# DLRM tower on one core: result stored as rows turned on TensorE, gathered groups and the last two chunks reordered, idle transposes at the start

## Chip, cores and metric

One NeuronCore of a Trainium2 chip (trn2) runs the whole program. The metric is the device time of one execution in microseconds (us); the time given for the kernel is the median of its runs.

## What is computed

For each of 512 samples, 27 embedding rows of 128 floats are looked up (one per table), all 351 pairwise dot products of the 27 rows are formed, 16 dense values are appended, and a small network (367 to 512 to 256 to 1, with biases and ReLU) gives one number per sample.

```python
e = jnp.stack([tbl_f[ids[:, f]] for f in range(27)], axis=1)      # 512 x 27 x 128
dot = jnp.einsum('bnd,bmd->bnm', e, e)
z = dot.reshape(512, 27 * 27)[:, [i * 27 + j for j in range(1, 27) for i in range(j)]]
h = jnp.concatenate([z, dense_ctx], axis=1)
h = jnp.maximum(h @ W_top1 + b_top1, 0.0)
h = jnp.maximum(h @ W_top2 + b_top2, 0.0)
y = h @ W_top3
```

All of it is fp32. The output `out` is 512 x 1.

## The kernel before

**Two ways to fetch a row.** The 12 smallest tables (about 1000 rows each, `WHOLE`) are loaded whole by SyncE's DMA queue, split in a high and a low part (`table_hi` on ScalarE, `table_lo` on VectorE, L460), and multiplied on TensorE with one-hot matrices made from the ids (VectorE L468 makes six of eight row blocks, ScalarE L528 and L534 two). One table is two plan steps of 8 matmuls of 512 columns each (L323); its product, which is already the transposed rows of all 512 samples, is copied to `rows_t` by ScalarE (L505). The other 15 features are gathered by GpSimd with 60 indirect DMAs (L296, 15 for each of four chunks of 128 samples), four features to a group (the last group of a chunk has three). TensorE turns each group with transposes (L336), and ScalarE or VectorE copies it to `rows_t` (`copy_group`, L248). GROUPS number 0 to 15, four to a chunk.

**Per chunk of 128 samples:** `fill` (four steps, 128 small matmuls, L353) forms the pair products in `prod_ps`; `pack` flips them with two VectorE transposes (L420), closes the ring (L424) and copies them to `packed` (VectorE two quads, ScalarE two, L402); `tiles` turns `packed` on TensorE (L365) and ScalarE copies it to `packed_t` (L550); `layer1` is 24 matmuls (L378) whose results VectorE (L438) and ScalarE (L558) turn into `h1_sb`; `layer2` is 8 matmuls (L390) and then two VectorE instructions (L444, L446), which leave one column of `y_sb` and signal `y_made`.

**What sets the order.** The string `ORDER` (L34) is written by hand, and TensorE, VectorE and ScalarE each walk the same list of steps in that order, every engine doing its own part of a step: w is half a table, g a group, f a quarter of a fill, p pack, T tiles, 1 and 2 the layers. VectorE and ScalarE make one-hot matrices two tables ahead (`AHEAD`). The single `prod_ps` holds one chunk's products, so a fill waits for the flips of the chunk before it (`flips_done`), and until the last table's product is copied the same banks hold table products (`WIDE_BANKS`). A fill also waits for every turn in the plan up to the latest group of its own chunk or the last table (`wait_turns` in `fill`). The last chunk's layers use `turned_ps` as their banks (`mlp_bank`), the other chunks `mlp_ps`. VectorE copies odd groups only if they stand ahead of the last table (`dve_turns`). SyncE stores `y_sb` by column after each chunk (L277): 128 values of 4 bytes each, one per partition, and then waits for all stores (`y_out`).

Of the kernel before, what the change touches and what calls it, by code (L numbers as in the profile page):

```python
# [25 lines left out]
P = 128  # L26
# [5 lines left out]


ORDER = (  # L34
    "wwgwwgwwgwwgwwgwwgwwgwwgwwgwwgwwww"
    "ffffpggffffTp1gg2ffffTp1g2gffffT1p2T12"
)
STEPS = {"w": "whole", "g": "group", "f": "fill", "p": "pack", "T": "tiles", "1": "layer1", "2": "layer2"}

# [15 lines left out]
def dlrm_tower_kernel(nc, dense, ids, ids_whole, tables, w1, b1, w2, b2, w3, out):  # L55
# [7 lines left out]
    CHUNKS = B // P  # L63
# [11 lines left out]
    PARTBUFS = 3  # L75
    AHEAD = PARTBUFS - 1
    FILLG = 8
    FILLS = NQ // FILLG

    TROWS = tables[0].shape[0]  # L80
# [23 lines left out]
    for letter in ORDER:  # L104
        n = sum(step == STEPS[letter] for step, _ in plan)
        plan.append((STEPS[letter], divmod(n, 2) if letter == "w" else divmod(n, FILLS) if letter == "f" else n))
    assert [ORDER.count(x) for x in "wgfpT12"] == [2 * WHOLE, len(GROUPS), FILLS * CHUNKS] + 4 * [CHUNKS]

# [11 lines left out]
    with ExitStack() as ctx:  # L120
        def sb(name, shape, dt=F32):
            return ctx.enter_context(nc.sbuf_tensor(name, shape, dt))

        def psum(name, shape):
            return ctx.enter_context(nc.psum_tensor(name, shape, F32))

        def sem(name):
            return ctx.enter_context(nc.semaphore(name))

        ids_sb = sb("ids_sb", [P, CHUNKS * NG], I32)  # L130
        ident = sb("ident", [P, P])
# [17 lines left out]
        h1_sb = sb("h1_sb", [P, T1, P])  # L149
        z_sb = sb("z_sb", [P, 2, H2])  # L150
        y_sb = sb("y_sb", [P, CHUNKS])

        turned_ps = [psum(f"turned_ps{i}", [P, TG, P]) for i in range(2)]

# [4 lines left out]
        mlp_ps = [psum("mlp_ps_dve", [P, 4, P]), psum("mlp_ps_act", [P, 4, P])]  # L159
# [13 lines left out]
        def mlp_bank(c, i):  # L173
            return turned_ps[i] if c == CHUNKS - 1 else mlp_ps[i]
# [4 lines left out]
        def h2_ps(c):  # L179

            return mlp_bank(c, 0)[:, HALF:2 * HALF, :].rearrange("p a b -> p (a b)")

        ids_in = sem("ids_in")
        ids_wide_in = [sem(f"ids_wide_in{k}") for k in range(WHOLE)]
# [28 lines left out]
        layer2 = sem("layer2")  # L213
        biased = sem("biased")
        y_made = sem("y_made")
        y_out = sem("y_out")
        LAYER_IN = 16 * (5 + KT)

# [34 lines left out]
        @block.sync  # L253
        def _(sp):
            sp.dma_start(ids_sb[:], ids).then_inc(ids_in, 16)
            for k in range(WHOLE):
                if k >= TABLEBUFS:

                    sp.wait_ge(lo_made, k - TABLEBUFS + 1)
                    sp.wait_ge(dve_onehot, 2 * (k - TABLEBUFS + 1))  # L260
                    sp.wait_ge(distance_made, ACT_BLOCKS * (k - TABLEBUFS + 1))
                sp.dma_start(ids_wide[:, k % TABLEBUFS, :],
                             ids_whole[k:k + 1, :].to_broadcast([TP, B])).then_inc(ids_wide_in[k], 16)
                sp.dma_start(table_sb[:, k % TABLEBUFS, :],
                             tables[k].rearrange("(p b) d -> p (b d)", b=BLOCKS)).then_inc(table_in[k], 16)
                if k == LAYERS_AFTER:
                    sp.dma_start(w1_sb[:], w1.rearrange("(k p) n -> p k n", p=P)).then_inc(layer_in, 16)
                    sp.dma_start(w2_sb[:], w2.rearrange("(t p) n -> p t n", p=P)).then_inc(layer_in, 16)
                    sp.dma_start(w3_sb[:], w3.to_broadcast([P, H2])).then_inc(layer_in, 16)
                    sp.dma_start(b1_sb[:], b1).then_inc(layer_in, 16)  # L270
                    sp.dma_start(b2_sb[:], b2.to_broadcast([P, H2])).then_inc(layer_in, 16)
                    for t, (lo, hi) in enumerate(DENSE):
                        sp.dma_start(packed_t[PAIRS:KSIZE[t], t, :], dense[lo:hi, :]).then_inc(layer_in, 16)

            for c in range(CHUNKS):
                sp.wait_ge(y_made, c + 1)
                sp.dma_start(out[c * P:(c + 1) * P, :], y_sb[:, c:c + 1]).then_inc(y_out, 16)  # L277
            sp.wait_ge(y_out, 16 * CHUNKS)

        @block.gpsimd  # L280
        def _(pool):
# [21 lines left out]
        def _(pe):  # L303
# [35 lines left out]
            def fill(x):  # L339
                c, f = x  # L340
                if f == 0:
# [3 lines left out]
                    if c == 0:  # L345
                        pe.wait_ge(margins_zero, 1)
                for k in range(FILLG):
                    m = FILLG * f + k
                    for g in range(SQ // PAIR):
# [33 lines left out]
            def layer2_(c):  # L383

                for t in range(T1):
                    if t < HALF:
                        pe.wait_ge(dve_h1, HALF * (c + 1))
                    else:
                        pe.wait_ge(act_h1, HALF * c + t - HALF + 1)
                    last = nc.tensor.matmul(h2_ps(c), h1_sb[:, t, :], w2_sb[:, t, :], start=(t == 0), stop=(t == T1 - 1))  # L390
                last.then_inc(layer2, 1)

            pe.wait_ge(ident_ready, 1)
            steps = {"whole": whole, "group": group, "fill": fill, "tiles": tiles,
                     "layer1": layer1_, "layer2": layer2_}
            for step, x in plan:
                if step in steps:
                    steps[step](x)

        def copy_ring(copy, c, q):  # L400

            return copy(packed[QUAD * q:QUAD * (q + 1), c % 2, :].rearrange("p (i t) -> p i t", t=STEPS_ROUND), ring(q))  # L402

        @block.vector
        def _(dve):
# [5 lines left out]
            def pack(c):  # L411

                dve.wait_ge(filled, FILLS * (c + 1))
                if c == 0:
# [26 lines left out]
            def layer2_(c):  # L441

                dve.wait_ge(layer2, c + 1)
                nc.vector.tensor_tensor(z_sb[:, 0, :], h2_ps(c), b2_sb[:], ALU.add).then_inc(biased, 1)  # L444
                dve.wait_ge(biased, c + 1)
                nc.vector.scalar_tensor_tensor(z_sb[:, 1, :], z_sb[:, 0, :], 0.0, w3_sb[:], ALU.max, ALU.mult,  # L446
                                               accum_out=y_sb[:, c:c + 1]).then_inc(y_made, 1)
# [39 lines left out]
            for step, x in plan:  # L487
                if (step, x) == ("fill", (0, 0)):
                    dve.wait_ge(layer_in, LAYER_IN)
                if step in steps:  # L490
                    steps[step](x)

        @block.scalar
        def _(act):
# [128 lines left out]
```

## Time and profile before

| | us |
|---|---|
| median of 3 runs | 125.16 (123.79 to 125.27) |
| the profiled execution | 126.05 |
| its span, first to last instruction | 124.2 |
| TensorE busy | 93.6 |
| VectorE busy | 80.2 |
| ScalarE busy | 68.5 |
| GpSimd busy | 63.2 |

PE is TensorE's matmul stream and PEld its weight loads, DVE is VectorE, ACT ScalarE, POOL GpSimd, and SP SyncE, which only issues DMAs and waits here. A "q" behind a name is that engine's queue of instructions that are not counted as busy. Starts in a timeline are microseconds from the span's start. L numbers are lines of the kernel. The profiled execution lies 1.85 us above its span and 0.89 us above the median.

### The profile page before, as it was taken

Reading aid. Unit: us, or ns where it says so; the run is one execution under the profiler, and the core shown is the slowest. Engines: PE = TensorE matmul, PEld = TensorE weight load, DVE = VectorE, ACT = ScalarE, POOL = GpSimd, SP = SyncE. Lnnn points to the kernel's source line nnn. Section 1 sums busy time; section 2 is a strip of 40 time slices with the busy share of each in tenths; the row PEclk is TensorE's granted clock in tenths of the full one; section 3 lists DMA queues with packets and bytes.
Section 4 is the critical chain, followed back from the end, with each engine's and each line's share of the span. In section 5 each row is a group of like instructions: output and inputs, shape, how many; then the busy total and the mean of one; then the engine's idle time right before and its main releaser. Section 6 shows DMA issues by size and latency. Waiting matters only on the chain.

```text
span 124.2 us, 2224 instructions
## 1 busy us (share of the span) xinstructions
PE 93.6 (75%) x904; PEld 78.8 (63%) x904; DVE 80.2 (65%) x83; ACT 68.5 (55%) x93; POOL 63.2 (51%) x67
## 2 busy tenths in 40 slices
PE   0049999999949479969996959899797879379300
PEld 0035788888838267848884949788785879269100
DVE  3199999999999999999910085862582107911200
ACT  4199999999999956889533008190153112511000
POOL 3878878878878878778777777760000000000000
PEclk9999999999999976999999999999999999967985
DMA  2999997785776969941121222211000000000000
GB/s 49 268 371 386 338 206 218 267 225 170 257 210 184 253 173 364 324 117 42 46 58 49 54 59 54 57 42 27 0 0 5 0 0 5 0 0 0 0 0 0
DMA packets 7498, 15.16 MB, mean 122 GB/s; under 512 B 2288, under 2 KB 3056, under 8 KB 7488
## 3 DMA queue, kind: packets, MB, share of 16 engines
q1 hardware_dynamic: 5568, 11.08, 29.0%
q0 software_dynamic: 1920, 3.94, 11.3%
q8 instruction: 7, 0.11, 0.5%
q14 instruction: 3, 0.02, 0.1%
HBM read 15.01 MB, written 0.00 MB: 121 GB/s over the span
## 4 chain that ended last, share of the span: by engine, by line
PE 35%; POOL 28%; issue 10%; DVE 9%; DMA 7%; ACT 4%; DVEq 0%
POOL rows L296 28%; PE prod_ps L353 12%; PE prod_ps L323 6%; DMA rows<-in_tbl,ids_sb 6%; DVE table_sb L420 5%; PE turned_ps L378 4%; PE mlp_ps_dve L390 3%; PE turned_ps L323 3%; PE mlp_ps_dve L378 3%; PE mlp_ps_act L378 2%; DMA ids_sb<-in_ids 1%; PE turned_ps L390 1%; DVE h_sb L438 1%; PE turned_ps L365 1%; ACT packed L402 1%
## 5 line engine op out<-in xcount | busy, mean ns | idle before, releaser
L296 POOL DMA_INDIRECT rows<-in_tbl,ids_sb x60 | 62.5, 1041 | 19.2 <-issue 18.0
L468 DVE TENSOR_TENSOR onehot<-ids_wide,mlp_ps_dve 128x1536 fp32r<-128x1536 int32 x24 | 40.9, 1748 | 3.4 <-DMA ids_wide<-in_ids_whole 3.4
L323 PE MATMUL prod_ps<-onehot,table_hi 128*128 128x512 f32 x64 | 18.7, 416 | 0.0
L323 PE MATMUL prod_ps<-onehot,table_lo 128*128 128x512 f32 x64 | 18.0, 405 | 0.0
L528 ACT ACTIVATE distance<-ids_wide,minus_row_no 128x512 f32<-128x512 int32 x24 | 16.0, 719 | 3.6 <-DMA ids_wide<-in_ids_whole 3.5
L420 DVE STREAM_TRANSPOSE table_sb<-prod_ps 128x864 f32<-128x864 f32 x8 | 8.2, 1061 | 13.8 <-PE prod_ps L353 13.8
L353 PE MATMUL prod_ps<-rows_t 128*59 128x54 f32 x512 | 14.7, 218 | 3.1 <-DVE table_sb L420 1.4
L353 PEld LDWEIGHTS prod_ps<-rows_t 128*59 128x59 f32 x512 | 14.2, 134 | 4.3 <-issue 1.9
L323 PE MATMUL turned_ps<-onehot,table_hi 128*128 128x512 f32 x32 | 10.7, 464 | 8.1 <-ACT table_hi L519 8.1
L460 DVE TENSOR_TENSOR table_lo<-table_sb,table_hi 128x1024 fp32r<-128x1024 f32 x12 | 14.5, 1218 | 0.3 <-ACT table_hi L519 0.3
L323 PEld LDWEIGHTS prod_ps<-onehot,table_lo 128*128 128x128 f32 x64 | 12.6, 197 | 2.8
L323 PEld LDWEIGHTS prod_ps<-onehot,table_hi 128*128 128x128 f32 x64 | 12.1, 197 | 2.3
L534 ACT ACTIVATE onehot<-distance 128x1024 fp32r<-128x1024 f32 x12 | 12.7, 1059 | 0.3
L402 ACT COPY packed<-table_sb 32x351 f32<-32x351 f32 x8 | 6.4, 806 | 11.6 <-DVE table_sb L424 8.5
L519 ACT CAST table_hi<-table_sb 128x1024 fp32r<-128x1024 f32 x12 | 12.7, 1057 | 0.2 <-DMA table_sb<-in_tbl 0.2
L323 PEld LDWEIGHTS turned_ps<-onehot,table_hi 128*128 128x128 f32 x32 | 6.8, 223 | 9.4 <-issue 8.0
L505 ACT COPY rows_t<-prod_ps 128x512 f32<-128x512 f32 x8 | 8.8, 1100 | 6.8 <-PE prod_ps L323 6.8
L323 PE MATMUL turned_ps<-onehot,table_lo 128*128 128x512 f32 x32 | 9.8, 434 | 0.2 <-DVE table_lo L460 0.2
L323 PEld LDWEIGHTS turned_ps<-onehot,table_lo 128*128 128x128 f32 x32 | 6.7, 214 | 2.4 <-DVE table_lo L460 0.9
L550 ACT COPY packed_t<-turned_ps 117x384 f32<-117x384 f32 x4 | 1.9, 478 | 11.0 <-PE turned_ps L365 11.0
L336 PE MATMUL turned_ps<-ident,rows 128*128 128x128 f32 x37 | 5.4, 275 | 2.5 <-DMA rows<-in_tbl,ids_sb 2.5
L390 PE MATMUL mlp_ps_dve<-w_sb,h_sb 128*128 128x256 f32 x24 | 5.9, 388 | 1.1 <-DVE h_sb L438 1.0
(40 smaller groups left out, 83.5 us busy)
## 6 DMA issues: line engine op xcount, KB each, us to landing
table_sb<-in_tbl SPq DMA_DIRECT2D x12, 512.0 KB, 5.3
ids_wide<-in_ids_whole SPq DMA_DIRECT2D x12, 256.0 KB, 4.4
rows<-in_tbl,ids_sb POOLq DMA_INDIRECT x60, 3.5
w_sb<-in_w SPq DMA_DIRECT2D x1, 768.0 KB
w_sb<-in_w SPq DMA_DIRECT2D x1, 512.0 KB
w_sb<-in_w SPq DMA_DIRECT2D x1, 128.0 KB
b_sb<-in_b SPq DMA_DIRECT2D x1, 128.0 KB
out_y<-y_sb SPq DMA_DIRECT2D x4, 0.5 KB
```

Of the source, the lines that this page charges most:

```text
L296: nc.gpsimd.indirect_dma_start(out=rows[:, c % ROWBUFS, slot - WHOLE, :], out_offset=None, in_=tables[slot][:, :], in_offset=bass.Indirect ...
L323: last = nc.tensor.matmul(ps[:].rearrange("d a b -> d (a b)")[:, 0:B], part[:, k % PARTBUFS, b * P:(b + 1) * P], onehot[:, k % PARTBUFS, b ...
L353: last = nc.tensor.matmul(prod_ps[PAIR * QUAD * g:PAIR * QUAD * g + rows_used, m, 0:PAIR * NF], two.rearrange("d s i -> d (s i)")[:, 0:row ...
L378: last = nc.tensor.matmul(h1_ps(c, t), w1_sb[0:KSIZE[k], k, t * P:(t + 1) * P], packed_t[0:KSIZE[k], k, c * P:(c + 1) * P], start=(k == 0) ...
L390: last = nc.tensor.matmul(h2_ps(c), h1_sb[:, t, :], w2_sb[:, t, :], start=(t == 0), stop=(t == T1 - 1))
L420: nc.vector.transpose(flipped[:, h, 0:NF * QUAD], prod_ps[:, :, NF * h:NF * (h + 1)].rearrange("p m j -> p j m")).then_inc(flips_done, 1)
L460: nc.vector.tensor_tensor(table_lo[:, k % PARTBUFS, :], table_sb[:, k % TABLEBUFS, :], table_hi[:, k % PARTBUFS, :].bitcast(F32), ALU.subt ...
L468: nc.vector.tensor_tensor(onehot[:, k % PARTBUFS, blocks[0]:blocks[-1] + 1, :], ids_wide[:, k % TABLEBUFS, :].unsqueeze(1).to_broadcast(sh ...
L505: nc.scalar.copy(rows_t[:, :, :, k].rearrange("d c b -> d (c b)"), turn_banks[bank_at[turn_at["whole", k]]][:].rearrange("d a b -> d (a b) ...
L519: nc.scalar.copy(table_hi[:, k % PARTBUFS, :], table_sb[:, k % TABLEBUFS, :]).then_inc(hi_made, 1)
L528: nc.scalar.activation(distance[:, i, :], ids_wide[:, k % TABLEBUFS, :], ACT.Abs, bias=minus_row_no[:, b:b + 1]).then_inc(distance_made, 1)
L534: nc.scalar.activation(onehot[:, k % PARTBUFS, DVE_BLOCKS:BLOCKS, :], distance[:], ACT.Relu, bias=1.0, scale=-1.0).then_inc(act_onehot, 1)
```

## The change

Four edits. (1) The four column stores of `y_sb` become one store at the end: TensorE turns the 128 x 4 `y_sb` into 4 x 128, VectorE copies that to `y_rows`, and SyncE writes four rows of 512 bytes. (2) In `ORDER`'s first line, groups 4 to 8 come one table later (group 4 after table 5, and so on), and group 9 comes after the last table. (3) In the second line, the third chunk's fill stands ahead of the first chunk's layer 2, one group comes ahead of that fill in place of two, and the last lines up to: third chunk's `T`, fourth chunk's fill and pack, third chunk's layer 1, fourth `T`, third layer 2, fourth layer 1 and layer 2. Before, the third chunk's layer 1 stood between the fourth chunk's fill and its pack. (4) TensorE begins with 28 transposes of `ident` into a bank that nothing else uses yet. The whole diff:

```diff
--- before.py
+++ after.py
@@ -32,8 +32,8 @@
 
 
 ORDER = (
-    "wwgwwgwwgwwgwwgwwgwwgwwgwwgwwgwwww"
-    "ffffpggffffTp1gg2ffffTp1g2gffffT1p2T12"
+    "wwgwwgwwgwwgwwwwgwwgwwgwwgwwgwwwwg"
+    "ffffpggffffTp1gffff2Tp1gg2gTffffp1T212"
 )
 STEPS = {"w": "whole", "g": "group", "f": "fill", "p": "pack", "T": "tiles", "1": "layer1", "2": "layer2"}
 
@@ -75,6 +75,7 @@
     PARTBUFS = 3
     AHEAD = PARTBUFS - 1
     FILLG = 8
+    WARM = 28
     FILLS = NQ // FILLG
 
     TROWS = tables[0].shape[0]
@@ -149,6 +150,7 @@
         h1_sb = sb("h1_sb", [P, T1, P])
         z_sb = sb("z_sb", [P, 2, H2])
         y_sb = sb("y_sb", [P, CHUNKS])
+        y_rows = sb("y_rows", [CHUNKS, P])
 
         turned_ps = [psum(f"turned_ps{i}", [P, TG, P]) for i in range(2)]
 
@@ -179,6 +181,8 @@
         def h2_ps(c):
 
             return mlp_bank(c, 0)[:, HALF:2 * HALF, :].rearrange("p a b -> p (a b)")
+
+        y_ps = mlp_ps[1][0:CHUNKS, 2, :]
 
         ids_in = sem("ids_in")
         ids_wide_in = [sem(f"ids_wide_in{k}") for k in range(WHOLE)]
@@ -213,6 +217,8 @@
         layer2 = sem("layer2")
         biased = sem("biased")
         y_made = sem("y_made")
+        y_turned = sem("y_turned")
+        y_copied = sem("y_copied")
         y_out = sem("y_out")
         LAYER_IN = 16 * (5 + KT)
 
@@ -272,10 +278,9 @@
                     for t, (lo, hi) in enumerate(DENSE):
                         sp.dma_start(packed_t[PAIRS:KSIZE[t], t, :], dense[lo:hi, :]).then_inc(layer_in, 16)
 
-            for c in range(CHUNKS):
-                sp.wait_ge(y_made, c + 1)
-                sp.dma_start(out[c * P:(c + 1) * P, :], y_sb[:, c:c + 1]).then_inc(y_out, 16)
-            sp.wait_ge(y_out, 16 * CHUNKS)
+            sp.wait_ge(y_copied, 1)
+            sp.dma_start(out.rearrange("(c p) o -> c (p o)", c=CHUNKS), y_rows[:]).then_inc(y_out, 16)
+            sp.wait_ge(y_out, 16)
 
         @block.gpsimd
         def _(pool):
@@ -391,11 +396,15 @@
                 last.then_inc(layer2, 1)
 
             pe.wait_ge(ident_ready, 1)
+            for n in range(WARM):
+                nc.tensor.transpose(mlp_ps[1][:, n % 4, :], ident[:], ident[:])
             steps = {"whole": whole, "group": group, "fill": fill, "tiles": tiles,
                      "layer1": layer1_, "layer2": layer2_}
             for step, x in plan:
                 if step in steps:
                     steps[step](x)
+            pe.wait_ge(y_made, CHUNKS)
+            nc.tensor.transpose(y_ps, y_sb[:], ident[:]).then_inc(y_turned, 1)
 
         def copy_ring(copy, c, q):
 
@@ -489,6 +498,8 @@
                     dve.wait_ge(layer_in, LAYER_IN)
                 if step in steps:
                     steps[step](x)
+            dve.wait_ge(y_turned, 1)
+            nc.vector.tensor_copy(y_rows[:], y_ps).then_inc(y_copied, 1)
 
         @block.scalar
         def _(act):
```

## Rows read from the trace of the kernel before

**Rows 1.** The page's first part: busy us, share of the span, instructions.
```profile
PE 93.6 (75%) x904; PEld 78.8 (63%) x904; DVE 80.2 (65%) x83; ACT 68.5 (55%) x93; POOL 63.2 (51%) x67
```

**Rows 2.** Table by stretch: start:end, length, busy us of each engine, granted TensorE clock, DMA share, GB/s.
```profile
15.40:35.70 20.30, 20.28 (x98) 16.38 (x95) 20.30 (x16) 20.17 (x26) 15.70 (x16) 1.00 0.76 221
...
44.20:59.30 15.10, 14.06 (x60) 11.22 (x61) 14.79 (x12) 12.55 (x16) 12.05 (x11) 0.89 0.67 201
```

**Rows 3.** Timeline of TensorE, 35 to 68: start, us, line, what, count, idle before.
```profile
37.46 0.63 PE L336 MATMUL prod_ps<-ident,rows 128*128 128x128 f32 x4 [1.78 <-DMA rows<-in_tbl,ids_sb]
...
44.20 0.63 PE L336 MATMUL turned_ps<-ident,rows 128*128 128x128 f32 x4 [2.47 <-DMA rows<-in_tbl,ids_sb]
...
46.02 1.91 PE L323 MATMUL prod_ps<-onehot,table_lo 128*128 128x512 f32 x4
...
55.11 0.63 PE L336 MATMUL prod_ps<-ident,rows 128*128 128x128 f32 x4 [1.03 <-DMA rows<-in_tbl,ids_sb]
...
59.61 1.17 PE L323 MATMUL prod_ps<-onehot,table_hi 128*128 128x512 f32 x4
...
66.06 1.07 PE L323 MATMUL prod_ps<-onehot,table_lo 128*128 128x512 f32 x4
```

**Rows 4.** Timeline of VectorE around the last one-hot matrices.
```profile
57.35 1.23 DVE L460 TENSOR_TENSOR table_lo<-table_sb,table_hi 128x1024 fp32r<-128x1024 f32 x1 [0.31 <-ACT table_hi L519]
58.49 3.41 DVE L468 TENSOR_TENSOR onehot<-ids_wide,mlp_ps_dve 128x1536 fp32r<-128x1536 int32 x2
```

**Rows 5.** Timeline of all engines: last product's copy, two fills, the last gather.
```profile
67.17 1.01 ACT L505 COPY rows_t<-prod_ps 128x512 f32<-128x512 f32 x1 [2.50 <-PE prod_ps L323]
...
68.23 3.68 PE L353 MATMUL prod_ps<-rows_t 128*59 128x54 f32 x128 [1.10 <-ACT rows_t L505]
...
74.21 3.68 PE L353 MATMUL prod_ps<-rows_t 128*59 128x54 f32 x128 [1.38 <-DVE table_sb L420]
...
82.27 0.94 POOL L296 DMA_INDIRECT rows<-in_tbl,ids_sb  x1 [0.30 <-issue]
```

**Rows 6.** Gather DMAs of `rows`: microseconds from issue to landing.
```profile
DMA to landing us min/median/max: 2.5/3.5/6.8
```

**Rows 7.** Timeline of all engines, the fourth chunk's fill to the end.
```profile
96.86 3.68 PE L353 MATMUL prod_ps<-rows_t 128*59 128x54 f32 x128 [0.57 <-ACT rows_t L248]
...
101.71 1.58 PE L378 MATMUL mlp_ps_dve<-packed_t,w_sb 122*128 122x128 f32 x12 [0.66 <-ACT packed_t L550]
...
103.40 0.61 DVE L438 TENSOR_SCALAR h_sb<-mlp_ps_dve,b_sb 128x128 f32<-128x128 f32 x2 [6.50 <-PE mlp_ps_dve L378]
103.92 2.04 DVE L420 STREAM_TRANSPOSE table_sb<-prod_ps 128x864 f32<-128x864 f32 x2
...
104.47 1.89 PE L390 MATMUL mlp_ps_dve<-w_sb,h_sb 128*128 128x256 f32 x8
...
106.67 1.58 ACT L402 COPY packed<-table_sb 32x351 f32<-32x351 f32 x2 [1.32 <-DVE table_sb L420]
...
108.39 0.56 PE L365 MATMUL turned_ps<-ident,packed 128*117 128x128 f32 x3 [2.03 <-ACT packed L402]
...
109.72 4.54 PE L378 MATMUL turned_ps<-packed_t,w_sb 122*128 122x128 f32 x24 [0.77 <-ACT packed_t L550]
...
116.48 0.42 DVE L446 SCALAR_TENSOR_TENSOR z_sb<-z_sb,w_sb 128x256 f32<-128x256 f32 x1
```

**Rows 8.** SyncE's own waits: who waited for whom, us, times, longest.
```profile
SPq L120 <- DMA out_y<-y_sb: 6.6, 1, 6.6
```

**Rows 9.** Table by stretch, just after the last store's issue, columns as above.
```profile
116.90:118.00 1.10, 0.00 (x0) 0.00 (x0) 0.02 (x2) 0.00 (x0) 0.00 (x0) 1.00 0.07 1
118.00:119.00 1.00, 0.00 (x0) 0.00 (x0) 0.00 (x0) 0.00 (x0) 0.00 (x0) 1.00 0.00 0
```

**Rows 10.** DMA issues: queue, count, KB, us to landing; an input load.
```profile
ids_sb<-in_ids SPq DMA_DIRECT2D x1, 30.0 KB, 1.8
```

**Rows 11.** Timeline, the start: a small VectorE copy to PSUM.
```profile
2.12 0.15 DVE L451 COPY mlp_ps_dve<-row_no 128x8 f32<-128x8 f32 x1
```

## The prediction, made before the changed kernel was timed

> **What bounds the kernel now.** I read the page's totals first: no engine is busy for more than 75% of the span [rows 1], so the time is made of stages with different limits. The table by stretch and the chain of waits then divide the span in four.
>
> From the start to about 62 us VectorE sets the pace. Between 15.4 and 35.7 it is busy 20.30 of 20.30 us, and TensorE 20.28, so the two are level there [rows 2]. VectorE goes on without a gap and ends its last pair of one-hot matrices at 58.49 + 3.41 = 61.90; its only wait near the end is 0.31 us for ScalarE [rows 4]. TensorE could finish soon after that. It does not, as it has fallen behind: three groups of transposes stand in its list before their gathers have landed, and cost it waits of 1.78, 2.47 and 1.03 us, at 37.46, 44.20 and 55.11. After the second of these its matmuls run at half speed for a while, 1.91 us for four where four take 1.07 later [rows 3], and the granted clock of that stretch is 0.89, a mixture of its two levels, 2.4 and 1.2 GHz [rows 2]. So the last two tables' products run from 59.61 to 66.06 + 1.07 = 67.13, 5.2 us after VectorE's last matrix [rows 3, 4]. The chain follows the gathers into this stage; what it shows is the late group, not GpSimd as a bound for all that follows.
>
> From 67.13 a copy of the last product and the first fill at 68.23 follow. From there each chunk is a ring of fill, flips, pack, `tiles` and layers; the first, second and fourth fill start at 68.23, 74.21 and 96.86 [rows 5, 7]. In the end the fourth chunk stands alone: VectorE's flips start at 103.92 although their fill ended at 96.86 + 3.68 = 100.54, since VectorE had to do the third chunk's `h1` at 103.40 first [rows 7]. Last, after `y` is made at about 116.90, only a store remains: SyncE waits 6.6 us for it [rows 8]. The DMA engines are 0.07 busy up to 118.0 and idle after [rows 9]; most of the wait is not moving of bytes as the rows count it.
>
> **The change, part by part.** *Groups later in the first line.* Group 4 goes behind table 5, 5 behind 6, 6 behind 7, 8 behind 9, 9 behind table 11. GpSimd's own order stays, and so do the landings. The groups of the waits that ended at 37.46, 44.20 and 55.11 (5, 6 and 8) now stand behind another table: 3.7 us of product (two tables are 67.13 - 59.61 = 7.5 us [rows 3]), which covers 1.78, 2.47 and 1.03 each. Group 8 needs its rows at about 55, and then table 10 takes 3.7 us, to 59.3. VectorE does the same work ahead of its last matrices and loses the 0.31, so these are ready at 61.90 - 0.31 = 61.6, the first of the two at 59.9. Table 11's first half is then done at 59.9 + 1.9 = 61.8, its second at 63.7. The copy and its hand-overs take 68.23 - 67.13 = 1.1 us [rows 3, 5], so the first fill starts at 64.8: **3.4 us earlier**. Group 9's four transposes (0.63 us) lie inside the 1.1 us of copy, and the first chunk's fill does not wait for them. The bounds are 0 (another late gather holds TensorE until 59.6) and 67.13 - 61.90 = 5.2 us less the 1.9 us of the last half table, 3.4: this term can only be smaller.
>
> *The idle transposes.* 28 of them at the 0.63/4 = 0.16 us of a group's [rows 3] are 4.4 us, 8.8 at half clock, in a time in which TensorE waits for its first table until about 8. VectorE sets the pace of that stage, so I price them at nothing. If that cover failed they would cost at most 2.4 us (8.8 from 1.6, less 8), of which VectorE's lead absorbs most.
>
> *Third fill ahead of layer 2, fewer groups before it.* The fill starts some 2.4 us earlier against the second (layer 2's 1.89 us and half a microsecond of transposes are behind it [rows 7]). But VectorE's list has the first chunk's `z` ahead of the third chunk's flips, so these flips wait for layer 2 all the same, and TensorE has the same work up to the fourth fill. I give this **nothing**, with 1 us either way, and keep the 96.86 - 68.23 = 28.6 us from the first fill to the fourth [rows 5, 7]. The gathers cannot hold it: the last is issued at 82.27 [rows 5] and takes 6.8 us at most [rows 6], while the last group is turned after 92.
>
> *Fourth flips ahead of the third layer 1.* Before, fourth fill to `y` is 96.86 to 116.90, 20.0 us. Now: fill and hand-over 3.8 (68.23 to the end at 71.9, and 0.1). From the start of the flips to the end of ScalarE's pack 108.25 - 103.92 = 4.3. Hand-over and transposes 0.14 + 0.56 = 0.7. Meanwhile TensorE has done the third layer 1, which fits in the 4.3. Layer 2 of the third chunk now stands in the way, 1.9, and covers the copy of the fourth tiles. Layer 1 of the fourth: 24 matmuls took 4.54 us at 109.72, but 12 took 1.58 at 101.71, so at full clock 3.1. From its end (114.26) to `y` (116.90) is 2.6 [rows 7]. The sum is 3.8 + 4.3 + 0.7 + 1.9 + 3.1 + 2.6 = 16.4: **3.6 us less**. The bounds are 16.4 and, at half clock in that layer 1, 17.9. I take full clock: TensorE's wait before the tiles shrinks from 2.03 us [rows 7] to about 1.4 (3.8 + 4.3 + 0.1 less the 3.7 of fill and 3.1 of layer 1), and 1.78 us at 37.46 lowered nothing while 2.47 did [rows 3]. What is queued behind the moved flips on VectorE is the third chunk's `h1`; TensorE's layer 2 waits for it, and it is done just as the fourth tiles are.
>
> *The store.* Three of the four stores lie hidden and go for nothing. The last runs from 116.9 to 123.9 (0.35 us of issue and the 6.6 [rows 8]), 128 pieces of 4 bytes; in its place come four of 512 bytes. No row shows a store of long rows. From above its price is that of the old, 6.95; from below the 1.8 us in which 30 KB of ids come in [rows 10]. The nearest rows are single DMAs of 512-byte rows, the gathers: 2.5 us at best, 3.5 in the middle of traffic [rows 6]. With no traffic I take 2.5, a gain of 4.45. Added is one transpose with its wait, 0.4 (one of the 0.63 us group's four, with the pipeline's fill), VectorE's copy of 4 x 128, between 0.15 [rows 11] and 0.3 (half of 0.61 [rows 7]), and three hand-overs of 0.04: 0.75. Net **3.7 us less**, between +0.75 and -4.4.
>
> The Trainium skill, "DMA: Bandwidth & Descriptors", Specifications, says that pieces under 512 bytes make the DMA engine read, modify and write. The same page, Anatomy of one DMA, puts a fixed cost of about 2 us on a DMA, most of it the wait for the memory's receipt. By these the new store would be 0.5 us shorter than my 2.5.
>
> **Sum.** 3.4 + 0 + 3.6 + 3.7 = 10.7 us. The profiled execution is 126.05, so 115.35 for the same kind of execution; it lies 0.89 above the median of the runs, so 125.16 - 10.7 = **114.5**.
>
> **The rivals.** (A) The store's completion does not depend on the size of its pieces. For it: the DMA engines are idle from 118.0 [rows 9], long before the semaphore comes. Against it: no input DMA needs more than 6.8 us even at full traffic. Then 4.45 us come back: 119.0. The receipt that the Trainium skill names in that Anatomy section is such a cost, and by its words heaviest for HBM. Chance 0.12. (B) The clock. TensorE works in shorter bursts now, with idle shares at each table, and if it falls before the last layer 1 that costs 1.5 us: 116.0. Chance 0.17. (C) The first line's gain does not come, because a group is still late or half clock returns: up to 3.4 back, 117.9. Chance 0.10. (D) Slower: with TensorE idle for a while at each table, the clock stays low through the one-hot stage. A table then takes four times 1.91 = 7.6 us in place of 3.7, against VectorE's 4.9, so it loses 2.7 each; from four such tables on the gain of 10.7 is gone, with eight the time is 114.5 + 21.6 = 136. Against it: the stretch to 35.7 keeps full clock [rows 2]. Chance 0.03. (E) A and C together give 122.4, and with the third fill's 1 us the wrong way 123.4, no change that can be told. Chance 0.05. My forecast has 0.53, within 113.4 to 115.6.
>
> **From cases to numbers.** Within 2% is 122.7 to 127.7, about what a measurement of this kernel can tell from no change. Only D is slower, only E lies within. Faster 0.92, same 0.05, slower 0.03. The range goes down to 113.0 (a store of 1.8 us, and a slightly fast median) and up to 118.0, which takes in B and C and leaves out A, D and E, 0.2.
>
> **What would show it.** In the profile after: no wait over 1 us of TensorE for `rows` between 35 and 56; the first fill at 64.8, and 28.6 us from it to the fourth; the fourth flips directly behind their fill; 24 matmuls of the last layer 1 in 3.1 us; 0.75 us from the last `z` to the store's issue, and SyncE's last wait at some 2.2 us. The prediction is wrong where the last wait stays near 6.6, where the granted clock drops in the last 15 us, or where the first fill starts after 66.

## The result and the profile after

The changed kernel takes 113.15 us (median of 4 runs, 112.99 to 113.33); the kernel before took 125.22 beside it (123.79 to 127.69). The ratio is 0.906 (95% interval 0.900 to 0.913). Executions more than 1.5% above the fastest of their kernel are left out of every ratio here, and stay in the medians and ranges. The profiled execution takes 113.14 us with a span of 111.3, against 126.05 and 124.2 before. So 12.9 us of span are gone between the two profiled executions, where the prediction's sum had 10.7; between the medians it is 12.1 us.

The engines' busy time after, in the form of [rows 1], and the granted TensorE clock in 40 slices of the span (9 is 90% or more of full):

```profile
PE 94.9 (85%) x933; PEld 79.7 (72%) x933; DVE 79.7 (72%) x83; ACT 68.5 (61%) x94; POOL 63.1 (57%) x67
...
PEclk9999999999999999999999999999999999999999
```

VectorE, ScalarE and GpSimd have the busy time they had, to 0.5 us. TensorE has 1.3 us more: its added transposes are 5.8 us, and in return fewer of its matmuls run at half speed. No slice of the clock is below full, where the profiled execution before had two such stretches. The row must be read with the matmuls beside it: before its first change it stands at full even where matmuls run at half speed, as the first experiment shows.

TensorE's timeline around the late groups, the counterpart of [rows 3]:

```profile
50.10 0.52 PE L341 MATMUL prod_ps<-ident,rows 128*128 128x128 f32 x3 [0.90 <-DMA rows<-in_tbl,ids_sb]
...
59.78 1.16 PE L328 MATMUL prod_ps<-onehot,table_hi 128*128 128x512 f32 x4 [1.02 <-DVE onehot L477]
...
64.80 3.68 PE L358 MATMUL prod_ps<-rows_t 128*59 128x54 f32 x128 [0.67 <-ACT rows_t L516]
```

TensorE still waits 0.90 us for the gather of group 7, hardly for group 8, which it turns at 54.31, and the waits of 1.78, 2.47 and 1.03 us are gone. TensorE now waits 1.02 us at 59.78 for VectorE's matrix, a sign that VectorE sets the pace up to the end of the stage. The first fill starts at 64.80, 3.43 us earlier than in [rows 5].

All engines from the third fill on, the counterpart of [rows 7]:

```profile
78.85 3.68 PE L358 MATMUL prod_ps<-rows_t 128*59 128x54 f32 x128
...
84.49 0.42 DVE L453 TENSOR_TENSOR z_sb<-mlp_ps_dve,b_sb 128x256 f32<-128x256 f32 x1 [5.10 <-PE mlp_ps_dve L395]
...
85.30 2.04 DVE L429 STREAM_TRANSPOSE table_sb<-prod_ps 128x864 f32<-128x864 f32 x2
...
93.12 3.68 PE L358 MATMUL prod_ps<-rows_t 128*59 128x54 f32 x128 [0.24 <-ACT rows_t L254]
...
96.84 2.05 DVE L429 STREAM_TRANSPOSE table_sb<-prod_ps 128x864 f32<-128x864 f32 x2 [3.69 <-PE prod_ps L358]
...
99.60 1.58 ACT L411 COPY packed<-table_sb 32x351 f32<-32x351 f32 x2 [6.15 <-DVE table_sb L429]
...
101.32 0.56 PE L370 MATMUL turned_ps<-ident,packed 128*117 128x128 f32 x3 [1.65 <-ACT packed L411]
...
101.74 1.99 PE L395 MATMUL mlp_ps_dve<-w_sb,h_sb 128*128 128x256 f32 x8
...
103.57 2.84 PE L383 MATMUL turned_ps<-packed_t,w_sb 122*128 122x128 f32 x24
...
108.99 0.08 DVE L455 DVE_READ_ACCUMULATOR z_sb<-z_sb,w_sb 128x1 f32 x1
...
109.74 0.27 SPq L282 DMA_DIRECT2D out_y<-y_rows  x1
```

The third chunk's flips start at 85.30, behind the two VectorE instructions of the first chunk's `z` at 84.49, although their fill ended at 82.53. The fourth flips at 96.84 follow their fill at once. The last layer 1 takes 2.84 us. `y` is made at 108.99 + 0.08 = 109.07, the store is issued at 109.74. SyncE's wait for it, as in [rows 8]:

```profile
SPq L121 <- DMA out_y<-y_rows: 0.9, 1, 0.9
```

0.9 us stand where there were 6.6.

### The profile page after: what moved, and what is told of

It is laid out like the page before. It is cut to its first block, busy times and chain, and to the rows that moved or that the text cites. A ratio compares the mean times of both kernels' runs of the same rounds, so it can differ in the third digit from the quotient of the medians.

```text
span 111.3 us, 2280 instructions
## 1 busy us (share of the span) xinstructions
PE 94.9 (85%) x933; PEld 79.7 (72%) x933; DVE 79.7 (72%) x83; ACT 68.5 (61%) x94; POOL 63.1 (57%) x67
## 4 chain that ended last, share of the span: by engine, by line
DVE 43%; PE 30%; issue 9%; DMA 9%; SPq 3%; ACT 3%; DVEq 0%
DVE onehot L477 22%; PE prod_ps L358 13%; DVE table_lo L469 10%; DMA table_sb<-in_tbl 9%; DVE table_sb L429 5%; PE mlp_ps_dve L395 5%; PE prod_ps L328 4%; PE turned_ps L383 2%; DVE rows_t L254 2%; SPq L268 2%; PE turned_ps L395 2%; PE mlp_ps_dve L383 1%; SPq L270 1%; PE mlp_ps_act L383 1%; PE turned_ps L370 1%
## 5 line engine op out<-in xcount | busy, mean ns | idle before, releaser
L328 PE MATMUL prod_ps<-onehot,table_hi 128*128 128x512 f32 x64 | 18.0, 402 | 1.7 <-DVE onehot L477 1.6
L328 PE MATMUL prod_ps<-onehot,table_lo 128*128 128x512 f32 x64 | 17.4, 393 | 0.1
L411 ACT COPY packed<-table_sb 32x351 f32<-32x351 f32 x8 | 6.4, 804 | 16.9 <-DVE table_sb L433 10.7
L328 PEld LDWEIGHTS prod_ps<-onehot,table_hi 128*128 128x128 f32 x64 | 11.4, 188 | 4.9 <-issue 2.9
L328 PEld LDWEIGHTS prod_ps<-onehot,table_lo 128*128 128x128 f32 x64 | 11.9, 188 | 3.1 <-DVE table_lo L469 0.5
L328 PE MATMUL turned_ps<-onehot,table_hi 128*128 128x512 f32 x32 | 9.3, 407 | 0.8 <-ACT table_hi L530 0.7
L328 PE MATMUL turned_ps<-onehot,table_lo 128*128 128x512 f32 x32 | 8.7, 395 | 0.8 <-DVE table_lo L469 0.8
L453 DVE TENSOR_TENSOR z_sb<-mlp_ps_dve,b_sb 128x256 f32<-128x256 f32 x3 | 1.3, 425 | 9.3 <-PE mlp_ps_dve L395 9.3
L328 PEld LDWEIGHTS turned_ps<-onehot,table_hi 128*128 128x128 f32 x32 | 5.7, 188 | 2.7 <-ACT table_hi L530 0.9
L328 PEld LDWEIGHTS turned_ps<-onehot,table_lo 128*128 128x128 f32 x32 | 5.9, 188 | 2.4 <-DVE table_lo L469 1.1
L400 PE MATMUL mlp_ps_act<-ident 128*128 128x128 f32 x28 | 5.6, 389 | 1.6 <-POOL ident L291 1.6
```

What stands on the lines that cost most here:

```text
L328: last = nc.tensor.matmul(ps[:].rearrange("d a b -> d (a b)")[:, 0:B], part[:, k % PARTBUFS, b * P:(b + 1) * P], onehot[:, k % PARTBUFS, b ...
```

## Experiments

**The idle transposes left out.** `- WARM = 28` / `+ WARM = 0`.

> The changed kernel without its 28 idle transposes. My theory: VectorE sets the pace of the one-hot stage, so the transposes buy nothing: the time stays within 0.4 us of the changed kernel's 113.15, the span near 111.3, the first fill starts at 64.8 to 65.0, although the first tables' matmuls take about 2.0 us for four again (1.2 with the transposes). Rival: TensorE's slow start delays the products that VectorE and ScalarE wait for, and the first fill comes 0.5 us later or more, the time 113.7 or more.

Measured: 113.07 us (113.03 to 113.19), span 111.2, ratio to the kernel before 0.907 (0.903 to 0.911). The first fill starts at 64.70, so the rival is out. Below, a group of the first table's matmuls in this run. The second block has the 28 transposes of the changed kernel with the shortest, middle and longest time of one in ns, and the same group of matmuls:

```profile
10.02 2.07 PE L328 MATMUL turned_ps<-onehot,table_lo 128*128 128x512 f32 x4 [0.21 <-DVE table_lo L469]
```

```profile
1.62 5.55 PE L400 MATMUL mlp_ps_act<-ident 128*128 128x128 f32 x28 [1.62 <-POOL ident L291]
...
L400 PE MATMUL mlp_ps_act<-ident x28: 272/421/475, 1.6 to 6.9; 128*128 128x128 f32 x28
...
10.12 1.20 PE L328 MATMUL turned_ps<-onehot,table_lo 128*128 128x512 f32 x4 [0.83 <-DVE table_lo L469]
```

The 28 take 5.55 us and end at 7.2, ahead of the first table. Most of them last about 421 ns and the last ones 272, so the rise falls within them, and the first table's matmuls come at full speed, 1.20 us for four in place of 2.07. It buys nothing, as VectorE sets the pace there. The granted clock reads 1.00 in both runs in this stretch, also where four matmuls take 2.07 us; the level is read from the matmuls' own length. Nor does the rise always last. In two of the nine profiled executions with these transposes (the column stores put back, and the last version below) the clock fell again within the first table. In the last version:

```profile
10.39 2.02 PE L328 MATMUL turned_ps<-onehot,table_lo 128*128 128x512 f32 x4 [0.84 <-DVE table_lo L467]
...
10.40:12.20 1.80, 1.80 (x4) 1.44 (x5) 1.80 (x2) 1.80 (x3) 1.50 (x2) 0.52 1.04 384
```

The second line is of the table by stretch, and its 0.52 is the granted clock.

**The column stores put back.** The last transpose and VectorE's copy go too; the lines that do this are left out below.

```diff
-            sp.wait_ge(y_copied, 1)
-            sp.dma_start(out.rearrange("(c p) o -> c (p o)", c=CHUNKS), y_rows[:]).then_inc(y_out, 16)
-            sp.wait_ge(y_out, 16)
+            for c in range(CHUNKS):
+                sp.wait_ge(y_made, c + 1)
+                sp.dma_start(out[c * P:(c + 1) * P, :], y_sb[:, c:c + 1]).then_inc(y_out, 16)
+            sp.wait_ge(y_out, 16 * CHUNKS)
```

> The changed kernel with the four old column stores of 4-byte pieces, and without the last transpose and copy. My theory: the new tail (0.65 us to turn, 1.2 us from issue to completion) against the old 6.95 us is the whole effect, so the time is 113.15 + 5.1 = 118.2, and SyncE's last wait is 6.6 us. Rival: the old store was slow because of what stood around it (three earlier stores, a throttled clock); then the last wait is under 4 us and the time below 116.

Measured: 118.60 us (118.46 to 123.50), span 116.7, ratio 0.951 (0.944 to 0.958). SyncE's wait for the last store:

```profile
SPq L121 <- DMA out_y<-y_sb: 6.7, 1, 6.7
```

It is 6.7 us in the new order too, and 118.2 was expected. The order around the store has no part in its wait. The three earlier stores still stand here; the ladder below has one such store without them, and it takes 6.7 us as well. So the rival is out.

**The row store alone** on the kernel before (the changed kernel with both lines of `ORDER` as before and `WARM = 0`).

> The kernel before with the turned row store alone (old order, no idle transposes). My theory: 5.1 us less than before, 125.2 - 5.1 = 120.1, last wait of SyncE 0.9 us, the first fill at 68.2 as before. Rival: the gain of the store needs the new order; then less than 3 us.

Measured: 120.24 us (118.18 to 121.17), ratio 0.967 (0.959 to 0.974). The last wait is 0.9 us, and the rival (less than 3 us) is out. The profiled execution was the one of 118.18, span 116.4, and it tells something that was not asked. Its timeline of TensorE, then of all engines:

```profile
43.90 0.63 PE L341 MATMUL turned_ps<-ident,rows 128*128 128x128 f32 x4 [2.31 <-DMA rows<-in_tbl,ids_sb]
...
54.46 0.63 PE L341 MATMUL prod_ps<-ident,rows 128*128 128x128 f32 x4 [1.47 <-DMA rows<-in_tbl,ids_sb]
```

```profile
67.58 3.68 PE L358 MATMUL prod_ps<-rows_t 128*59 128x54 f32 x128 [1.10 <-ACT rows_t L516]
...
95.71 3.68 PE L358 MATMUL prod_ps<-rows_t 128*59 128x54 f32 x128 [0.57 <-ACT rows_t L254]
...
107.24 0.56 PE L370 MATMUL turned_ps<-ident,packed 128*117 128x128 f32 x3 [2.03 <-ACT packed L411]
...
108.57 2.92 PE L383 MATMUL turned_ps<-packed_t,w_sb 122*128 122x128 f32 x24 [0.77 <-ACT packed_t L561]
```

This is the old order, with the old waits of 2.31 us at 43.9 and 2.03 us before the last tiles. But no half clock follows either wait: the last 24 matmuls take 2.92 us, not 4.54. So in the old order the clock falls in some executions and not in others. The fall before the last layer 1 was worth 4.54 - 2.92 = 1.6 us to the profiled execution of the kernel before.

The fall around 46 us was worth nothing to it. The first fill starts at 67.58 here and at 68.23 there, but these 0.65 us are the landing of group 8: TensorE turns it at 54.46 here and at 55.11 there [rows 3], after a wait in both (1.47 and 1.03 us), and the first fill follows 13.12 us later in both. GpSimd issued that group's last gather at the same time (47.99 and 47.93), so the landing differs and not its issue. What the half clock cost before 55.11 only shortened the wait there.

**The first line of `ORDER` alone** on the kernel before.

> The kernel before with the first line of ORDER alone changed (groups 4 to 9 later). My theory: the first fill starts at 64.8 in place of 68.23, and all that follows keeps its distance, so 125.2 - 3.4 = 121.8. Rival: the gathers or TensorE's list take the gain back later (a fill waiting for its group); then the first fill is early but the fourth is not, and the time is 123 or more.

Measured: 122.56 us (121.92 to 123.00), ratio 0.984 (0.978 to 0.990). The first and the fourth fill, a wait between them, and the last layer 1:

```profile
64.78 3.68 PE L353 MATMUL prod_ps<-rows_t 128*59 128x54 f32 x128 [0.67 <-ACT rows_t L505]
...
90.37 0.61 DVE L438 TENSOR_SCALAR h_sb<-mlp_ps_dve,b_sb 128x128 f32<-128x128 f32 x2 [1.05 <-PE mlp_ps_act L378]
...
93.93 3.68 PE L353 MATMUL prod_ps<-rows_t 128*59 128x54 f32 x128 [0.57 <-ACT rows_t L248]
...
106.88 2.92 PE L378 MATMUL turned_ps<-packed_t,w_sb 122*128 122x128 f32 x24 [0.86 <-ACT packed_t L550]
```

The first fill is at 64.78, as forecast. The fourth comes 29.15 us later, not 28.6. The half microsecond is in a wait of VectorE, and ScalarE beside it, ahead of the second chunk's `h1`: 1.05 us here and 0.54 in the profiled kernel before. It is put down to TensorE, whose matmuls had ended at 89.1. The wait is there in the two executions of this middle order that store by column, and in neither of the two that store rows (the row store alone, and the run with layer 2 ahead of the third fill below). In the trace's semaphore events TensorE's signal comes 0.05 us behind the last completion of the column store in flight, 90.28 behind 90.23 here and 93.21 behind 93.16 before. That points at the store. It is not shown: the column stores in the new order bring no such wait.

So the first line gives its 3.4 us at the first fill, and 0.5 of it is lost again behind it. The run comes to 122.56 where 121.8 was expected. By the ratio the gain is 1.0 to 2.2%.

**The second line alone** on the kernel before.

> The kernel before with the second line of ORDER alone changed. My theory: the fourth fill to the last result takes 16.0 us in place of 20.0, and the first fill to the fourth 28.3 in place of 28.6, so 125.1 - 4.3 = 120.8. Rival: a third of the gain is the clock of the last layer 1 and hangs on the first line too (the late groups, the half clock around 46 us); then the last 24 matmuls still take over 4 us and the time is 122 or more.

Measured: 121.39 us (121.26 to 124.62), ratio 0.977 (0.960 to 0.994), where 120.8 was expected.

```profile
43.85 1.09 PE L336 MATMUL turned_ps<-ident,rows 128*128 128x128 f32 x4 [2.34 <-DMA rows<-in_tbl,ids_sb]
...
67.92 3.68 PE L353 MATMUL prod_ps<-rows_t 128*59 128x54 f32 x128 [1.10 <-ACT rows_t L505]
...
96.24 3.68 PE L353 MATMUL prod_ps<-rows_t 128*59 128x54 f32 x128 [0.24 <-ACT rows_t L248]
...
106.69 2.84 PE L378 MATMUL turned_ps<-packed_t,w_sb 122*128 122x128 f32 x24
```

From the first fill to the fourth 28.32 us, from the fourth to `y` (112.19) 15.95, both just as in the changed kernel, and the last layer 1 at full clock without the first line's help, though the clock falls behind the wait of 2.34 us at 43.85 (four transposes take 1.09 us in place of 0.63). The rival is out. As before, that early fall does not reach the first fill, which follows 13.13 us behind the turn of group 8, at 54.79.

**One swap undone:** the third layer 1 ahead of the fourth pack again.

```diff
-    "ffffpggffffTp1gffff2Tp1gg2gTffffp1T212"
+    "ffffpggffffTp1gffff2Tp1gg2gTffff1pT212"
```

> The changed kernel with one swap undone: the third chunk's layer 1 stands ahead of the fourth chunk's pack again. My theory: VectorE's flips start behind the third h1, at about 100.3 in place of 96.84; layer 2 of the third chunk does not move back in time, so 2.9 to 3.5 us more, 116.3. If TensorE's longer idle time then lowers its clock in the last layer 1, 1.5 us more, 117.8. Rival: the gain came from layer 2's new place, not from the flips; then under 1.5 us more.

Measured: 117.42 us (116.77 to 118.04), ratio 0.947 (0.933 to 0.961). TensorE and VectorE, and the stretch by stretch table as in [rows 2]:

```profile
93.56 3.68 PE L358 MATMUL prod_ps<-rows_t 128*59 128x54 f32 x128 [0.24 <-ACT rows_t L254]
...
99.41 2.04 DVE L429 STREAM_TRANSPOSE table_sb<-prod_ps 128x864 f32<-128x864 f32 x2
...
103.88 0.96 PE L370 MATMUL turned_ps<-ident,packed 128*117 128x128 f32 x3 [3.76 <-ACT packed L411]
...
104.63 3.10 PE L395 MATMUL mlp_ps_dve<-w_sb,h_sb 128*128 128x256 f32 x8
...
107.56 2.84 PE L383 MATMUL turned_ps<-packed_t,w_sb 122*128 122x128 f32 x24
```

```profile
105.00:107.00 2.00, 2.00 (x6) 1.58 (x5) 0.00 (x0) 0.35 (x1) 0.00 (x0) 0.50 0.00 0
```

The flips start 5.85 us after their fill's start in place of 3.72, 2.1 us later: VectorE waits for only half of layer 1 before its `h1`, so less than the expected 2.9 to 3.5. TensorE then idles 3.76 us (1.65 in the changed kernel), and its clock falls to half. Not the last layer 1 but the transposes (0.96 us) and layer 2 (3.10) run slow. Fourth fill to `y` is 113.06 - 93.56 = 19.5 in place of 15.95. That is 3.5 us more, 2.1 of it the later flips and the rest the half clock. So the flips' new place carries this part, and the rival (under 1.5 us) is out.

**Layer 2 and a group ahead of the third fill again.**

```diff
-    "ffffpggffffTp1gffff2Tp1gg2gTffffp1T212"
+    "ffffpggffffTp1gg2ffffTp1g2gTffffp1T212"
```

> The changed kernel with the middle of ORDER's second line as before (two groups and the first chunk's layer 2 ahead of the third chunk's fill, one group behind). My theory: the move is worth nothing, as VectorE's flips wait for the first chunk's z in both: the fourth fill starts 28.3 to 29.2 us after the first, time 113.1 to 113.9. Rival: the earlier third fill carries a part of the gain, then 114.3 or more.

Measured: 113.04 us (112.89 to 113.24), the changed kernel's own time.

```profile
65.09 3.68 PE L358 MATMUL prod_ps<-rows_t 128*59 128x54 f32 x128 [0.67 <-ACT rows_t L516]
...
81.66 3.68 PE L358 MATMUL prod_ps<-rows_t 128*59 128x54 f32 x128
...
85.38 2.05 DVE L429 STREAM_TRANSPOSE table_sb<-prod_ps 128x864 f32<-128x864 f32 x2 [2.73 <-PE prod_ps L358]
...
93.22 3.68 PE L358 MATMUL prod_ps<-rows_t 128*59 128x54 f32 x128 [0.24 <-ACT rows_t L254]
```

The third fill starts 2.5 us later relative to the first, and the fourth 28.13 us after it, as good as with the change (28.32). The move is worth nothing, but not for the reason expected. The third flips do not wait for the first chunk's `z` in both: here `z` is done at 82.7 and they wait 2.73 us for their own fill, which ends at 85.34; in the changed kernel they wait for `z`. In both they start 20.3 to 20.5 us after the first fill, since TensorE has to do layer 2 and the fill one behind the other ahead of them, in either order.

**The store by itself.** Three runs, each executed once. First one store of `y_sb` in 512 pieces of 4 bytes, without turning:

> The changed kernel, but its single store at the end takes y_sb as it is: 512 pieces of 4 bytes in one DMA, no turning. Theory P (the price is by piece): four times as many pieces as one old store had, so the wait after the issue is about four times 6.6 us less a fixed part of 0.9, some 20 to 26 us, span 130 or more. Theory F (any store of pieces under 512 bytes pays one fixed delay): the wait stays at about 6.6 us, span 116.5.

```profile
SPq L121 <- DMA out_y<-y_sb: 7.7, 1, 7.7
```

119.28 us, span 117.5. Four times the pieces cost 1.1 us more than 6.6, not 20: theory P falls. Theory F is 1.1 us off, and falls with the next run. Then 128 pieces of 16 bytes:

> The changed kernel with one store of y_sb in 128 pieces of 16 bytes, one for each partition, no turning. The values leave in another order than the result asks for; the bytes moved are the same 2 KB. Theory P (by piece): as long as one old store, 6.6 us. Theory B (by byte or by touched address range): with the bytes of four old stores well above 6.6, or, if what costs is the many pieces that fall in one short stretch of memory, below 6.6 as they spread over 2 KB in place of 512 bytes: 3 us or less.

```profile
SPq L121 <- DMA out_y<-y_sb: 1.1, 1, 1.1
```

112.78 us, span 110.9. As many pieces as one old store had, four times the bytes, and the wait is 1.1 us, though they too are under 512 bytes. (This run leaves the results in another order, and shows the store alone.) Then a ladder of stores, each issued when the one before was complete; SyncE's instructions, start and length:

> The changed kernel with seven more stores ahead of its own, one after the other, each waited for: (1) 128 pieces of 4 bytes side by side, (2) 128 of 4 bytes at a step of 16, (3) 128 of 8 bytes at a step of 16, (4) 128 of 8 bytes side by side, (5) 16 pieces of 4 bytes, (6) one piece of 4 bytes, (7) 128 of 16 bytes side by side, (8) the four rows. Theory S (the size of a piece decides: under some size it pays 5.7 us): 1, 2, 5 and 6 all take about 6.6 us after the issue, 7 and 8 about 1. Theory N (what costs is how many pieces share a short stretch of memory): 1 takes 6.6, 2 (a quarter as many in each 64 bytes, as in 7) about 1, 5 in between and 6 about 1. 3 and 4 show the size or the sharing in the same way at 8 bytes.

```profile
109.76 0.38 SPq L283 DMA_DIRECT2D out_y<-y_sb  x1
116.84 0.37 SPq L285 DMA_DIRECT2D out_y<-y_sb  x1
119.50 0.33 SPq L287 DMA_DIRECT2D out_y<-y_sb  x1
121.37 0.33 SPq L289 DMA_DIRECT2D out_y<-y_sb  x1
124.71 0.33 SPq L291 DMA_DIRECT2D out_y<-y_sb  x1
126.90 0.25 SPq L293 DMA_DIRECT2D out_y<-y_sb  x1
127.97 0.35 SPq L295 DMA_DIRECT2D out_y<-y_sb  x1
129.97 0.26 SPq L297 DMA_DIRECT2D out_y<-y_rows  x1
```

From the end of one issue to the next start: (1) 6.7, (2) 2.3, (3) 1.5, (4) 3.0, (5) 1.8, (6) 0.8, (7) 1.6 us, and (8) 0.9 by the wait at the end. Theory S falls: the same 4 bytes in 128 pieces take 6.7 us side by side and 2.3 at a step of 16, one piece takes 0.8. With 128 pieces it goes by how densely they lie. Counted per 64 bytes (a length taken for counting alone, no run tests it), 16 take 6.7, 8 take 3.0, 4 take 1.5 to 2.3. Theory N holds for these, but not as a full account: 16 pieces in one stretch of 64 bytes, alone, take 1.8 us and not 6.7, so at one density the number counts too. What adds up between the stretches stays open.

**A version beyond the change.** In the changed kernel the second chunk's layer 2 stands ahead of the fourth fill, which does not need it, and the groups that this fill needs come late. Here the groups come earlier and that layer 2 comes behind the fill.

```diff
-    "ffffpggffffTp1gffff2Tp1gg2gTffffp1T212"
+    "ffffpggffffTp1gffff2Tgggp1ffff2Tp1T212"
```

> A further step: the last three groups stand directly behind the third chunk's tiles step of chunk 1 (ahead of the third pack), and the fourth chunk's fill ahead of the third's... that is, line two reads ffffpggffffTp1gffff2Tgggp1ffff2Tp1T212: the second chunk's layer 2 comes behind the fourth fill. My theory: the fourth fill is held by its groups and by layer 2, not by flips_done; it starts near 89.2 in place of 93.12, VectorE's flips near 95.5 in place of 96.84, as z of the second chunk is then in their way, and the time is 1.0 to 1.3 us less: 112.0. Rival: the late landing of the last gather, or ScalarE's copies ahead of its pack, hold up layer 1 of the second chunk; then no gain or a loss of up to 1 us.

Measured: 111.76 us (111.64 to 111.90), ratio 0.904 (0.896 to 0.912), against 0.914 (0.907 to 0.922) for the run of 113.04 beside it on the same chip. 

```profile
89.06 3.68 PE L358 MATMUL prod_ps<-rows_t 128*59 128x54 f32 x128
...
95.51 2.04 DVE L429 STREAM_TRANSPOSE table_sb<-prod_ps 128x864 f32<-128x864 f32 x2
```

The fill starts at 89.06, 4 us earlier, and the flips at 95.51, 1.3 us earlier: they now wait for `z`, as reckoned. With the store of 16-byte pieces and no turning (the lines that take the turning out are left out):

```diff
+            sp.wait_ge(y_made, CHUNKS)
+            sp.dma_start(out.rearrange("(p c) o -> p (c o)", c=CHUNKS), y_sb[:]).then_inc(y_out, 16)
...
+    chunks = B // P
+    samples = np.arange(B).reshape(P, chunks).T.reshape(B)
+    ids = a["ids"][samples][:, order].reshape(B // P, P // QUAD, QUAD, NF).transpose(0, 2, 1, 3).reshape(B // P, P, NF)
...
+        "dense": np.ascontiguousarray(a["dense_ctx"][samples].T),
```

> The version of e10 with the store of 16-byte pieces and no turning; the host lays the samples out so that partition p holds samples 4p to 4p + 3, one of each chunk, and the result is in order. My theory: e10 less 0.4 us for the turning that is gone (0.65) and the store that takes 0.2 us more: 111.6. If e10 gives nothing, 112.8.

Measured: 111.46 us (111.36 to 111.67), ratio 0.902 (0.894 to 0.909), 0.3 us below the version without it. The store is issued at 108.04, 0.03 us after `y` is made, and SyncE waits 1.1 us.

## Why the prediction was right, and where it was not

The time lies within the range, 0.15 us above its low end, and below the 113.4 to 115.6 of the forecast itself. Three of the four places of gain held; the store was priced too high. Step by step, each in the spans of the two profiled executions:

| step | predicted | measured |
|---|---|---|
| first fill earlier (68.23 to 64.80) | 3.4 | 3.43 |
| first fill to fourth (28.63 to 28.32) | 0 | 0.3 |
| fourth fill to `y` (20.05 to 15.95) | 3.6 | 4.1 |
| `y` to the end (7.3 to 2.23) | 3.7 | 5.1 |
| sum | 10.7 | 12.9 |

**The first line.** The last matrix was put at 61.6 and came at 57.89 + 3.41 = 61.30; the first fill was put at 64.8 and came at 64.80. (The term's upper bound, 5.2 less 1.9, is 3.3 and not 3.4.) The old order reaches the first fill at 68.23, 67.92 and 67.58 in three profiled executions, each 13.1 us behind the turn of group 8. So the last late group alone sets the 2.8 to 3.4 us; the two waits ahead of it and the half clock around 46 us, which the prediction counts with it, went into its wait.

**The idle transposes.** Priced at nothing, and they bring nothing.

**The third fill.** Priced at nothing, and worth nothing. Half of the reason failed: the flips wait for `z` only in the new order, and for their own fill in the old one. What holds is its second half, that TensorE has the same work. The 0.3 us in the table are no gain of this move: the old middle order took 28.13, 28.13, 28.63 and 29.15 us in four profiled executions, and the new one takes 28.32.

**The fourth flips.** Hand-over, pack and tail were as reckoned (96.84 to 101.18 is 4.34, from the end of layer 1 to `y` is 2.66). Layer 2 in the way cost 1.7, not 1.9, and the last layer 1 took 2.84, not 3.1. The argument for full clock there was wrong in its form: 1.78 us of idle had lowered nothing and 2.47 had, so a shorter wait looked like the reason. The runs show old orders with waits of 2.31 and 2.03 us and no fall behind them, so the length of the wait alone does not decide. That no fall came behind the 1.65 us of the changed kernel fits the forecast and is not shown to be its effect. Of the 4.1 us, 2.5 are left against the old order with a steady clock (114.14 - 95.71 = 18.4 from the fourth fill to `y`, less 15.95); 1.6 is a fall that the profiled execution happened to have, and the forecast's 3.6 counts 1.4 of it.

**The store.** This is the term that was mis-sized. It was put at 2.5 us from issue to completion, with 1.8 as the lowest, both from input DMAs; it measured 0.27 + 0.9 = 1.2. The old one measured 0.33 + 6.7 = 7.0 in the new order too, so the gain of this term was 5.8 and not 4.45. The turning was put at 0.75 and took 0.67. The net, 5.1, lies outside the term's own bound of 4.4: a load is no lower bound for a store. The 512-byte rule and the fixed cost of about 2 us that the Trainium skill's "DMA: Bandwidth & Descriptors" states (Specifications and Anatomy of one DMA) give the sign, the second for DMAs that GpSimd issues, but neither is what the rows show here: pieces of 16 bytes are as good as rows of 512 (1.1 against 0.9 us), and the whole of the small store takes 1.2.

**The rivals.** A (completion independent of the size of the pieces) is refuted by the waits of 0.9 and 6.7 us, though the ladder shows that size is not what decides either. C is refuted by the first fill at 64.80, and at 64.78 with the first line alone, and E falls with A and C. D is refuted by the matmuls of the tables, four in 1.07 to 1.19 us from 11 us on. B did not happen in the changed kernel: its four runs have a granted clock of 0.996 to 1.0. A fall of this kind did come with the swap undone.

The store's 1.35 us is all that lies between 114.5 and 113.15, and that is partly luck: the profiles gained another 0.8 us in the two middle stages, and the medians 0.8 us less than the profiles.

**What the parts do not add up to.** By the ratios the row store alone gives 3.3%, the first line 1.6 and the second 2.3, 7.2% together (each uncertain by 0.7, 0.6 and 1.7), where the whole gives 9.4. Whether the rest is error or comes from the parts together is open. One candidate is the clock: the granted clock is 0.996 to 1.0 in each run of the changed kernel, but lies between 0.957 and 1.0 in those of the row store alone, whose fastest, of 118.18 us, is the one with 1.0.

## What to carry to other kernels

Where one engine makes operands and another waits in a fixed list, put anything that depends on a slow gather one step behind its landing: the wait then lies beside work, and it costs nothing to the engine that sets the pace. Before a result leaves the core, look at the last wait of the DMA queue against what moves in it; a column of single floats side by side in memory took 6.7 us where four floats to a partition took 1.1. Laying out the samples so saves the turning as well, 0.3 us here, about as much as runs of one kernel differ. To know why a move wins or loses nothing, look at what the next engine waits for in both orders. Of several waits one behind the other, the last may be the only one that counts. A part of a gain that is read from one profiled execution can be a fall of the clock that another execution does not have; compare more than one execution of the old kernel before you put a price on it.

## What the chip showed that was not expected

- The completion of a store of 2 KB or less went more by how densely its pieces lie than by their number or size: 128 pieces of 4 bytes side by side 6.7 us, 128 at a step of 16 bytes 2.3, 128 of 16 bytes 1.1 to 1.6. At the highest density 16 pieces took 1.8 us and 512 took 7.7, and a single piece 0.8.
- The DMA engines are busy for a small part of that time alone [rows 9]; a low DMA share does not say that a store is done.
- Transposes alone raised the clock: of 28 with nothing else on TensorE the first took 421 ns and more and the last 272, and the first table's matmuls ran at full speed behind them, at half without them. The Trainium skill, "TensorE: Matmul & The Clock Gate", Part 4, says that the full clock does not engage for TensorE's transpose mode. The rows here, of fp32 `nc.tensor.transpose` calls that the trace lists as MATMUL, say otherwise, and they decide.
- Idle times of TensorE of one length had half clock behind them in one execution and not in another: 2.03 us in the kernel before, but not in the row store alone nor in the first line alone; 2.34 and 2.47 us, but not 2.31. The 3.76 us of the swap undone had it in the one execution profiled.
